# A mixture-of-experts stage in chunks: the routing of the next chunk moved to other places of four engines' programs

**Profile.** The page is one execution under the profiler, slowest core; times in us unless marked ns, Lnnn a source line. Parts: engine busy times, 40 slices in busy tenths (PEclk is TensorE's granted clock), DMA queues, the critical chain, the costliest instruction groups (busy, mean ns, idle before and its releaser), DMA issues.

```text
span 2232.4 us, 45743 instructions
## 1 busy us (share of the span) xinstructions
PE 2109.0 (94%) x17072; PEld 1593.9 (71%) x17072; DVE 1494.5 (67%) x2529; ACT 1245.9 (56%) x2695; POOL 477.7 (21%) x806
## 2 busy tenths in 40 slices
PE   6999999999999999999999999998899789997797
PEld 4777777787777777778777777775555566665565
DVE  4666676666666667666666666675666668786465
ACT  2555555555555555555555555554665278888665
POOL 3100000100000000010000001003776335555433
PEclk9999999999999999999999999999999789999799
DMA  3000000000000000000000000000000000000000
GB/s 104 4 2 3 4 2 3 2 4 3 2 4 2 4 4 2 3 2 4 3 2 4 2 3 4 1 1 1 1 2 1 1 2 2 2 3 2 2 9 14
DMA packets 58209, 12.17 MB, mean 5 GB/s; under 512 B 55183, under 2 KB 56911, under 8 KB 57807
## 3 DMA queue, kind: packets, MB, share of 16 engines
q1 hardware_dynamic: 58063, 10.15, 2.6%
HBM read 9.09 MB, written 1.05 MB: 5 GB/s over the span
## 4 chain that ended last, share of the span: by engine, by line
PE 70%; POOL 10%; issue 10%; DVE 6%; ACT 4%; SPq 0%; DMA 0%; POOLq 0%; DVEq 0%; ACTq 0%
PE bank L989 21%; PE bank L982 15%; PE bank L984 14%; PE bank L974 7%; PE bank L966 2%; POOL p_sc L839 2%; PE bank L1288 2%; POOL p_sc L751 1%; PE bank L1316 1%; DVE p_max L2390 1%; PE bank L1174 1%; ACT p_sc L1812 1%; DVE p_sum L2395 1%; POOL ln_rstd L733 1%; DVE bank L2418 1%
## 5 line engine op out<-in xcount | busy, mean ns | idle before, releaser
L2034 DVE SCALAR_TENSOR_TENSOR prod_bd<-bank,neg_b,abar 128x450 f32<-128x450 f32 x684 | 468.6, 685 | 441.3 <-PE bank L989 429.3
L1558 ACT ACTIVATE ah_sb<-bank 128x450 f32<-128x450 f32 x684 | 373.8, 546 | 632.3 <-PE bank L984 632.1
L989 PE MATMUL bank<-ah_sb,w_s 128*128 128x450 f32 x1368 | 628.8, 541 | 0.0
L982 PEld LDWEIGHTS bank<-mix,h_sb 128*128 128x128 f32 x2736 | 466.1, 189 | 192.7 <-issue 178.2
L982 PE MATMUL bank<-mix,h_sb 128*128 128x150 f32 x2736 | 581.2, 294 | 0.7 <-ACT h_sb L1554 0.7
L984 PE MATMUL bank<-mix,h_sb 97*128 97x150 f32 x2736 | 574.8, 291 | 0.0
L1554 ACT ACTIVATE h_sb<-bank 128x512 f32<-128x512 f32 (+1 forms) x684 | 406.4, 595 | 65.7 <-PE bank L974 39.4
L984 PEld LDWEIGHTS bank<-mix,h_sb 97*128 97x128 f32 x2736 | 436.5, 190 | 0.0
L974 PE MATMUL bank<-w_hl,y_hl 128*128 128x512 f32 (+1 forms) x684 | 423.8, 620 | 7.2 <-DVE y_hl L2026 7.2
L2043 DVE TENSOR_REDUCE sT<-prod_bd 128x900 f32 (+1 forms) x342 | 372.7, 1090 | 40.6 <-DVE prod_bd L2034 16.2
L599 POOL COPY pT<-p_sc 75x144 f32<-75x144 f32 x172 | 52.0, 330 | 1032.7 <-PE bank L966 1026.7
(11 more groups left out here) (373 smaller groups left out, 2513.2 us busy)
## 6 DMA issues: line engine op xcount, KB each, us to landing
p_sc<-in_x_dram SPq DMA_DIRECT2D x42, 56.2 KB, 2.0
p_sc<-in_x_dram SPq DMA_DIRECT2D x44, 28.1 KB, 2.4
lat_w<-in_lat_w_dram SPq DMA_DIRECT2D x1, 1024.0 KB, 5.1
vw<-in_q_w_dram SPq DMA_DIRECT2D x1, 1024.0 KB, 5.7
out_dram<-hN SPq DMA_DIRECT2D x8, 128.0 KB, 1.9
rows<-in_rows_dram SPq DMA_DIRECT2D x1, 516.0 KB, 3.6
pT<-in_w_blocks_dram SPq DMA_DIRECT2D x1, 512.0 KB
vw<-in_e_w_dram SPq DMA_DIRECT2D x1, 512.0 KB, 5.1
```

The costliest lines, as they stand in the source:

```text
L982: nc.tensor.matmul(ah_ps[pair][:, at:at + 2 * V], h0_sb[:, k % 2, 0, chans], mix[:, 0], start=(q == 0), stop=False, skip_group_check=True)
L989: nc.tensor.matmul(z_ps[pair][:, 0:PAIR_V], w1_s[:], ah_sb[:, pair, :], start=True, stop=True).then_inc(z_done, 1)
L1558: nc.scalar.activation(ah_sb[:, pair, :], ah_ps[pair][:, 0:PAIR_V], ACT.Copy).then_inc(ah_ready, 1)
L2034: vec.scalar_tensor_tensor(prod[:, k % 2, pair].rearrange("p (j v) -> p j v", v=V), z_ps[pair][:, 0:PAIR_V].rearrange("p (j v) -> p j v", ...
```

**Timings so far.**

| what | value |
|---|---|
| median of 3 runs (lowest, highest) | 2234.64 us (2226.4, 2235.46) |
| profiled execution, its own time | 2234.25 us |
| span of the profiled execution | 2232.4 us |
| TensorE matmul busy | 2109.0 us, 94% |
| VectorE, ScalarE, GpSimd busy | 67%, 56%, 21% |

**Computes.**

```python
mu = jnp.mean(x, axis=-1, keepdims=True)
var = jnp.mean(jnp.square(x - mu), axis=-1, keepdims=True)
xn = (x - mu) * jax.lax.rsqrt(var + EPS) * gamma + beta
logits = jnp.einsum('bsd,de->bse', xn, Wr) + br
top_vals, top_idx = jax.lax.top_k(logits, K)            # K = 2 of E = 8
w = jax.nn.softmax(top_vals, axis=-1)
w_full = jnp.einsum('bsk,bske->bse', w, jax.nn.one_hot(top_idx, E, dtype=w.dtype))
for e in range(E):
    h = jax.nn.gelu(jnp.einsum('bsd,dh->bsh', xn, W1[e]) + b1[e], approximate=False)
    y = y + (jnp.einsum('bsh,hd->bsd', h, W2[e]) + b2[e]) * w_full[..., e, None]
```

**Change tried.** On VectorE `route_top` of the next chunk moves from the second group to the first, and `route_weights` from the third to the second. On ScalarE the copies of the weights' first and second terms move to the second and the third group, and the copy of the transposed weights ahead of that of the transposed rows. On GpSimd `weight_rest` moves ahead of `rows_scale`. On TensorE the weights' transposes move from behind the second products of the fourth group's turn to behind those of the third group's, and the rows' transposes from ahead of the last `second` of the step to behind it.

```diff
@@ -928,10 +928,10 @@
             def gelu_step(c, back, front, more):
                 if front:
                     gap_power(c + 1)
+                    weight_rest(c + 1)
                 if more:
                     rows_scale(c + 2)
                 if front:
-                    weight_rest(c + 1)
                     weight_low(c + 1)
                 if back:
                     out_scale(c - 1)
@@ -1523,18 +1523,18 @@
                             weights_of(c, par, e)
                     if g == 0 and front and back:
                         router(c + 1, 1 - par)
-                    if g == 3 and more:
-                        if not back:
-                            pe.wait_ge(o_read, CHUNKS)
-                        rows_T(c + 2)
                     if g > 0:
                         if g == 1:
                             offsets(c, par)
                         second(c, par, g - 1)
                     elif back:
                         second(c - 1, 1 - par, GROUPS1 - 1)
-                    if g == 3 and front:
+                    if g == 2 and front:
                         weights8_T(c + 1)
+                    if g == 3 and more:
+                        if not back:
+                            pe.wait_ge(o_read, CHUNKS)
+                        rows_T(c + 2)
 
             first_group()
             gelu_step(0, 0, False, True, True)
@@ -1925,16 +1925,18 @@
                         copy_pT(CHUNKS - 1, 3, values_ps=last_T_ps)
                     if g == 0 and more:
                         rows_centre(c + 2)
-                    if g == 2 and back:
-                        out_centre(c - 1)
+                    if g == 1 and front:
+                        weight_high(c + 1)
+                    if g == 2:
+                        if front:
+                            weight_mid(c + 1)
+                        if back:
+                            out_centre(c - 1)
                     if g == 3:
                         if front:
-                            weight_high(c + 1)
-                            weight_mid(c + 1)
+                            weight_copy(c + 1, 1 - par)
                         if more:
                             rows_high(c + 2, par)
-                        if front:
-                            weight_copy(c + 1, 1 - par)
 
             weight_copy(0, 0)
             copy_pT(CHUNKS - 1, 2)
@@ -2553,8 +2555,11 @@
                         weigh(c, e)
                     if g == 0 and not back:
                         take_out(CHUNKS - 1)
-                    if g == 0 and more:
-                        rows_sum(c + 2)
+                    if g == 0:
+                        if more:
+                            rows_sum(c + 2)
+                        if front:
+                            route_top(c + 1)
                     if g == 1:
                         if not back:
                             out_var(CHUNKS - 1)
@@ -2563,9 +2568,7 @@
                         if more:
                             rows_var(c + 2)
                         if front:
-                            route_top(c + 1)
-                    if g == 2 and front:
-                        route_weights(c + 1)
+                            route_weights(c + 1)
                     if g == 3:
                         if back:
                             moe_var(c - 1)
```

**Forecast.** TensorE fills most of a last-stage step; its longer wait and slower clock add 11 to 13 us over five full steps, plus about 1 us each for the first and seventh: some 13.5 us, so 2248 us, between 2240 and 2256.

**Outcome.** The edit cost 0.96% of the run time.

The changed kernel takes 2253.45 us at the median of 4 runs (2248.0 to 2256.19), against 2232.21 us (2226.4 to 2235.46) for the kernel before. The ratio is 1.0096, with a 95% interval of 1.0075 to 1.0118: slower by about 21 us.

A forecast was written before the change was run, and what follows sets the result against it.

The forecast's parts named there:

- The stall moves from the rows' transposes to the weights' transposes: TensorE, last stage: the 1.25 us stall at the rows' transposes goes; TensorE stands about 4.1 us instead of 1.6.
- a chain of 5.15 us: Last stage, full step: from VectorE's variance at 2145.7 us through weights, copies, scaling and third term to transposes near 2150.85.
- The forming of the weights: Last stage, a link of the chain behind the variance: takes some 1.45 us, by the later undisturbed stretch.
- GpSimd's scaling of the rows: Last stage, GpSimd: about 2.7 us of scaling stands ahead of the third term, which itself takes 0.3 us.
- a clean one: Last stage, full step: rows' transposes end at 2154.2 us, before near 2152.4; 1.85 us more than a clean step.
- The longer stall costs clock in most steps: Last stage: with a 4 us stall the clock falls in most steps, and longer; a step takes 17.5 to 18 us.
- For the five steps 11 to 13 us: Last stage: five full steps of 17.5 to 18 us against 15.3 on average add 11 to 13 us.
- the mean of 15.3 us: Last stage: average step of the kernel before, against which the forecast step of 17.5 to 18 us was set.
- The first and the seventh step: Last stage, outside the five full steps: the change adds about 1 us to each.
- The forecast sum of 13.5 us: Whole kernel: five full steps plus the first and the seventh add some 13.5 us, 2248 us in all.
- the range: Whole kernel: predicted time between 2240 and 2256 us, around 2248 us; chance of slower 0.69.
- begins in the first group: Last stage, VectorE: the change fills idle time in the first group with the choice of the top two.

**Why the prediction held, and which terms were mis-sized.**

The main cause: the change puts TensorE's transposes of the next chunk's routing weights in front of the last group's work, where the third of the three terms that the weights are split into is not yet there. TensorE stands for 3.5 us in every full step, the last group's products, the second products and the rows' transposes all start behind that stall, and in the stretch behind it TensorE's clock fell: the same 47 matmuls took 5.02 us at a mean granted clock of 0.67, or 6.15 us at 0.52, near half of the full one. With these transposes alone put behind the second products of the fourth group's turn, and every other move of the change kept, the kernel took 2229.06 us, against 2233.28 us for the kernel before in the same comparison; the changed kernel had taken 2253.45 us in its own, against 2232.21 us. A full step fell from 18.23 us to 14.00 us, where the kernel before took 15.13 us (means of five, each from the bias products of one step to those of the next).

Point by point:

- The stall moves from the rows' transposes to the weights' transposes. This was right. The 1.25 us ahead of the rows' transposes vanished, and 3.5 us came ahead of the others. The forecast was 4.1 us, from a chain of 5.15 us between the variance of the rows and the transposes (its terms as written add up to 5.05 us); measured were 4.84 us (2146.57 to 2151.41). The forming of the weights took the forecast 1.45 us (2146.48 to 2147.93).
- GpSimd's scaling of the rows, in order ahead of the third term, is part of that chain. Right: with the third term made first, the stall was 1.9 us and the mean full step 15.28 us, near the 15.13 us before the change.
- With the clock up, a step would take 1.85 us more than a clean one. With the stall filled by twelve unneeded products the clock stayed at 1.00 and a step took 16.25 us. That is 1.75 us above the shorter steps of before, 14.50 us.
- The longer stall costs clock in most steps, for a step of 17.5 to 18 us. It fell in every one of the five, and the mean is 18.23 us. Of the 3.1 us that a step lost (18.23 against 15.13), filling the stall gave back 2.0: more than half of the loss is the clock, and some 1.1 us is left for the waits, net of the stall that the change took away. For the five steps 11 to 13 us had been forecast, and they cost 15.5: the step was sized a little too low, and the mean of 15.3 us that it was set against a little too high, since three of the five steps of before were short ones.
- The first and the seventh step cost about 1 us each. The first step is the term that was most mis-sized: it cost 4.3 us (22.56 against 18.23), and the seventh 0.4. The forecast sum of 13.5 us became 20.3 us in the traces and 21.2 us between the medians. The time stayed in the range in part by luck: the range reached to 2256 us, and the sum had been set on 2234.64 us, where the kernel before came to 2232.21 us with one more run, which took 2.4 us off the miss.

The forecast read only the full steps. The first one waits for something of its own, as its timeline after the change shows (start us, us, engine, line, operation, xcount, and in brackets the idle time ahead and what ended it):

```profile
2106.84 0.41 DVE L2448 TENSOR_REDUCE ln_var<-xsq 128x4 f32<-128x256 f32 x1
...
2108.95 0.61 POOL L879 TENSOR_TENSOR hN<-xc,ln_rstd 128x256 f32<-128x256 f32 x1 [0.18 <-POOL ln_rstd L876]
2109.51 1.01 POOL L798 TENSOR_TENSOR gap_e<-e_base,gap 128x4 f32<-128x4 f32 x1
...
2110.55 0.17 DVE L2374 TENSOR_SCALAR w_first<-gap_e 128x4 f32<-128x4 f32 x1 [2.97 <-POOL gap_e L798]
...
2115.50 0.66 PE L1263 MATMUL bank<-ident_bf,w_terms 128*96 128x128 bf16 x4 [7.00 <-POOL w_terms L806]
```

In the first step GpSimd still has the last norm of the stage before on its hands (L879), and the power of the gap (L798) stands behind it in its program. VectorE had the gap (between the two largest logits) at 2104.1 us but gets its power only at 2110.5 us, so the whole chain to the transposes starts 3 us later, and TensorE stands for 7.0 us instead of 3.5. This is read from the timeline; no run moved that norm. That the routing "begins in the first group" helps nothing there: the engine that has the next link isn't free. With the transposes put late the first step still took 19.68 us against 18.23, so about a third of its loss is the early routing's own: ScalarE is held for the weights (5.85 us) ahead of the third group's GELUs, and TensorE waited 4.39 us for the first of them.

The Trainium skill, page "Perfetto Trace Analysis", section "Matmul Optimizations", says that TensorE scales its power with its use and that matmuls should come back to back; the traces agree, as the work behind an empty stall took 5.02 to 6.15 us at a granted clock of 0.67 to 0.52, and 3.27 us at 1.00 behind a filled one. The Trainium skill, page "TensorE: Matmul & The Clock Gate", section "Architectural detail", calls ScalarE's queue a strict FIFO; the trace agrees, as the fifth expert's GELU, whose product was made by 2145.9 us, began at 2148.10 us, behind the copy that waited 3.25 us for the weights.

**What to carry to other kernels.**

When work that waits on a long chain of other engines is placed in the program of the engine that bounds the kernel, what counts is what stands behind it: put it behind all work of the step that is ready, not where its own inputs were hoped to be early. Starting a chain sooner gains little while a link in its middle stays in order behind other work; follow the last link (here the third term, behind the scaling of the rows: made ahead of it, the stall fell from 3.5 to 1.9 us) and price the first step of a loop apart, since it shares engines with the stage before. The stall of TensorE had two prices here, its length and the slower clock behind it, and filling it with products that nobody needs told the two apart. When two orders of a program are compared by stretches of a trace, choose a mark that the change does not move.

**What the runs showed of the hardware.**

The extra work made the kernel faster: 60 unneeded 128x512 products in the changed kernel's five stalls of 3.5 us took the median from 2253.45 to 2245.12 us. The clock also fell behind stalls much shorter than 3.5 us, and not always: of the five full steps with a 1.9 us stall, in the kernel with the third term made ahead of the scaling, two were granted 0.89 and three 1.00, in turn, while all five with stalls of 0.9 and 0.3 us, in the kernel with the transposes late, had 1.00.
